# Staging of the last W2 and W1 blocks, and the order of three token tiles' chains beside the first output tiles

**Trace summary.** How to read it: one execution, slowest core, us unless ns; L and a number is a source line. 1 busy time by engine, 2 the same in 40 slices (tenths; PEclk the granted TensorE clock), 3 DMA queues, 4 the chain that set the end, 5 groups by cost and what they waited for, 6 DMA issues and landing times.

```text
span 1087.8 us, 15707 instructions; the slowest of 8 cores (1076.5 to 1087.8 us)
## 1 busy us (share of the span) xinstructions
PE 1041.5 (96%) x5536; PEld 540.4 (50%) x5536; DVE 639.7 (59%) x693; ACT 349.0 (32%) x448; POOL 248.8 (23%) x433
## 2 busy tenths in 40 slices
PE   3999999999999999999999899888999999999996
PEld 1566666666665444444444344333444444444442
DVE  2746556656655888889769896575643455320032
ACT  3633333333333343332333334013430243023200
POOL 4431223212211333243314030222221132110011
PEclk9999999999999999999999999998999999999998
DMA  9498777765587699988996689455342235210012
GB/s 209 110 194 133 119 96 124 102 99 89 81 111 138 116 152 191 223 180 189 189 246 169 208 257 293 157 162 177 97 138 97 80 105 116 74 73 20 1 59 78
DMA packets 90428, 148.10 MB, mean 136 GB/s; under 512 B 31280, under 2 KB 47664, under 8 KB 90352
## 3 DMA queue, kind: packets, MB, share of 16 engines
q1 hardware_dynamic: 41968, 98.86, 29.4%
q0 software_dynamic: 23040, 41.95, 27.1%
q10 hardware_dynamic: 25344, 6.29, 4.7%
HBM read 157.43 MB, written 25.30 MB: 168 GB/s over the span
## 4 chain that ended last, share of the span: by engine, by line
PE 76%; DMA 9%; DVE 8%; issue 3%; POOL 2%; ACT 1%; SPq 0%; DVEq 0%; POOLq 0%; ACTq 0%
PE G L704 42%; PE Hp L744 15%; PE Op L758 15%; DMA y2T<-Sb 3%; DMA S<-w 3%; PE G L686 2%; DMA HX<-w 2%; DMA xs<-xin 1%; DVE w2t L921 1%; PE T L654 1%; DVE gb L838 1%; DVE bnb L785 1%; DVE bnb L786 1%; DVE acc L847 1%; DVE S L884 1%
## 5 line engine op out<-in xcount | busy, mean ns | idle before, releaser
L704 PE MATMUL G<-y1B,wb 128*128 128x512 bf16 (+2 forms) x1344 | 280.3, 370 | 1.6 <-ACT gb L1149 1.6
L704 PE MATMUL G<-y1A,wb 128*128 128x347 bf16 (+1 forms) x1680 | 254.8, 313 | 0.1
L758 PE MATMUL Op<-w2t,h 128*128 128x512 bf16 x1024 | 223.6, 381 | 6.6 <-DVE S L948 5.3
L744 PE MATMUL Hp<-y2T,w1t 128*128 128x512 bf16 x1024 | 225.7, 383 | 4.2 <-DMA y2T<-Sb 4.2
L704 PEld LDWEIGHTS G<-y1A,wb 128*128 128x128 bf16 x1680 | 163.5, 97 | 89.5 <-issue 0.3
L704 PEld LDWEIGHTS G<-y1B,wb 128*128 128x128 bf16 x1344 | 131.2, 98 | 146.5 <-issue 1.8
L838 DVE TENSOR_TENSOR gb<-gb,v 128x2048 f32<-128x2048 f32 x60 | 137.4, 2291 | 104.4 <-ACT gb L1146 79.3
L758 PEld LDWEIGHTS Op<-w2t,h 128*128 128x128 bf16 x1024 | 100.4, 98 | 129.2 <-issue 9.9
L744 PEld LDWEIGHTS Hp<-y2T,w1t 128*128 128x128 bf16 x1024 | 101.1, 99 | 127.7 <-issue 9.6
L536 POOL DMA_DIRECT2D wb<-wg x160 | 87.5, 548 | 307.7 <-PE G L704 294.0
L847 DVE TENSOR_TENSOR acc<-acc,gb 128x1024 f32<-128x1024 f32 (+1 forms) x120 | 148.0, 1233 | 16.6 <-DVE gb L838 5.5
(11 more groups left out here) (82 smaller groups left out, 596.6 us busy)
## 6 DMA issues: line engine op xcount, KB each, us to landing
wb<-wg POOLq DMA_DIRECT2D x160, 256.0 KB, 6.5
HX<-w SPq DMA_DIRECT2D x35, 512.0 KB, 8.2
xs<-xin SPq DMA_DIRECT2D x17, 512.0 KB, 6.3
an_d<-an SPq DMA_DIRECT2D x16, 512.0 KB, 6.4
S<-xo SPq DMA_DIRECT2D x16, 512.0 KB, 4.1
S<-an_d SPq DMA_DIRECT2D x16, 512.0 KB, 5.1
x_d<-S SPq DMA_DIRECT2D x16, 512.0 KB, 3.0
S<-x_d SPq DMA_DIRECT2D x16, 512.0 KB, 3.7
```

The source lines that it names most:

```text
L704: t = e.matmul(G[g % 2][:, b * 512:b * 512 + n], wb[g % NW][:, ko * 128:(ko + 1) * 128], src[:, ko * w + c:ko * w + c + n], start=(ko == 0 ...
L744: t = e.matmul(Hp[m % 3][:, :], w1t[:, ko * H + mg * 128:ko * H + (mg + 1) * 128], y2T[b % 2][:, ko * 512:(ko + 1) * 512], start=(ko == 0) ...
L758: t = e.matmul(Op[i % 2][:, oh * 512:(oh + 1) * 512], h[:, ko * 512 + sub * 128:ko * 512 + (sub + 1) * 128], _ap(w2t, oh * 16384 + ko * 25 ...
```

**Starting point.**

| what | value |
|---|---|
| time, median of 3 runs | 1090.04 us (1089.81 to 1198.21) |
| the profiled execution's own time | 1089.59 us |
| its span, slowest core (all: 1076.5 to 1087.8 us) | 1087.8 us |
| busy: TensorE, VectorE, ScalarE, GpSimd | 1041.5, 639.7, 349.0, 248.8 us |
| chain that ended last: TensorE, DMA, VectorE | 76%, 9%, 8% of the span |
| `S<-an_d`, `S<-xo`, `S<-x_d`, 512 KB each, issue to landing (median) | 5.1, 4.1, 3.7 us |
| granted TensorE clock, mean of the slowest core | 0.991 of full speed |

**Task.**

```python
def attn(x, gate_W, value_W, gamma, beta):        # SHIFTS = (-32,-16,-4,-1,1,4,16,32), n = 9
    v = einsum('bld,ed->ble', x, value_W)
    stacked = stack([v] + [roll(v, -s, axis=1) for s in SHIFTS], axis=2)
    gates = sigmoid(einsum('bld,ed->ble', x, gate_W)).reshape(B, L, n, D)
    out = sum(stacked * gates, axis=2)
    return layernorm(out) * gamma + beta

def ffn(x, W1, b1, W2, b2, scale):                # H = 4096
    lt = x[:, 1:17]; even = lt[:, ::2]; odd = lt[:, 1::2]
    m1 = (even[:, :4, :, None] * odd[:, :4, None, :]).reshape(B, H, D)
    m2 = (even[:, 4:, :, None] * odd[:, 4:, None, :]).reshape(B, D, H)
    h = gelu(x @ (W1 + scale * m1).T + b1)        # exact gelu
    return h @ (W2 + scale * m2).T + b2

x = x + layernorm(attn(layernorm(x), ...))
x = x + layernorm(ffn(layernorm(x), ...))
```

**Change tried.** The last two W2 blocks go through `S[2]` and `an[0]` in place of `S[1]` and `S[2]`; the waits that guard these buffers follow. SyncE asks for W1 blocks 29 to 31 ahead of W2 blocks 2 and 3, for b2 and the tile `ca(5)` ahead of W2 blocks 30 and 31, and for `ca(7)`, `ca(8)`, `ca(9)` one step earlier. VectorE, GpSimd and ScalarE work on the chains of tiles 6, 7 and 8 and on the output tiles 0, 1 and 2 in another order, and `y2(5)` and `y2_turn(5)` stand later among the gelus.

```diff
--- before.py
+++ after.py
@@ -112,7 +112,7 @@
 
 
 
-W2_SEQ = [0, 1, 9, 10, 11, 4, 2, 3, 7, 8, 5, 6, 0, 1, 9, 10, 7, 8, 5, 6, 0, 1, 9, 10, 5, 6, 0, 1, 5, 6, 0, 1]
+W2_SEQ = [0, 1, 9, 10, 11, 4, 2, 3, 7, 8, 5, 6, 0, 1, 9, 10, 7, 8, 5, 6, 0, 1, 9, 10, 5, 6, 0, 1, 5, 6, 1, 5]
 W2_SLOT = [3, 5, 7, 9, 1]
 
 
@@ -298,7 +298,7 @@
                         e.wait_ge(s_yt[p % 2], yt(p))
                 else:
                     if i <= 6:
-                        e.wait_ge(s_w2u, 31 if i == 5 else 32)
+                        e.wait_ge(s_w2u, 27 if i == 5 else 32)
                     else:
                         p = i - 2
                         e.wait_ge(s_x1[p % 2], 16 * (p // 2 + 1))
@@ -364,7 +364,7 @@
 
             def load_xr(i):
                 if i == 0:
-                    e.wait_ge(s_w2u, 32)
+                    e.wait_ge(s_w2u, 31)
                 else:
                     e.wait_ge(s_out, 16 * i)
                 e.wait_ge(s_x1[i % 2], 16 * (i // 2 + 1))
@@ -433,14 +433,14 @@
                 if g == 150:
                     store_x1(3)
                 if g == 153:
-                    load_w2(2)
+                    load_w1(29)
+                    load_w1(30)
                     load_ca(4)
                     load_cx(4)
-                    load_w1(29)
-                    load_w1(30)
+                    load_w2(2)
                 if g == 155:
+                    load_w1(31)
                     load_w2(3)
-                    load_w1(31)
                 if g == 157:
                     load_w2(4)
             for i in range(5, 8):
@@ -458,29 +458,31 @@
             for i in range(17, 21):
                 load_w2(i)
             load_e(7)
-            for i in range(21, 32):
+            for i in range(21, 30):
                 load_w2(i)
+            e.wait_ge(s_w2u, 24)
+            e.dma_start(S[0][:, :], _ap(b2_d, 0, [[0, 128], [1, D]])).then_inc(s_b2, 16)
             load_ca(5)
+            load_w2(30)
+            load_w2(31)
             load_xr(0)
-            e.wait_ge(s_w2u, 32)
-            e.dma_start(S[0][:, :], _ap(b2_d, 0, [[0, 128], [1, D]])).then_inc(s_b2, 16)
             load_cx(5)
             load_ca(6)
             store_x1(5)
+            load_ca(7)
             load_cx(6)
             store_out(0)
             load_xr(1)
-            load_ca(7)
             store_x1(6)
             load_cx(7)
+            load_ca(8)
             store_out(1)
             load_xr(2)
-            load_ca(8)
             store_x1(7)
             load_cx(8)
+            load_ca(9)
             store_out(2)
             load_xr(3)
-            load_ca(9)
             for b in (1, 2):
                 i = 4 * b + 4
                 store_out(4 * b - 1)
@@ -612,11 +614,17 @@
                 r3(i + 1)
 
             chain(4)
-            chain(5)
+            r1(6)
+            r2(6)
+            r1(7)
+            r3(6)
+            r2(7)
             ro(0)
-            chain(6)
+            r1(8)
+            r3(7)
+            r2(8)
             ro(1)
-            chain(7)
+            r3(8)
             ro(2)
             for b in (1, 2):
                 ro(4 * b - 1)
@@ -992,16 +1000,26 @@
                 if i == 10:
                     step_d(5)
                     step_e(5)
-            chain(6)
+            step_a(6)
+            step_b(6)
+            step_c(6)
+            step_a(7)
+            step_d(6)
+            step_e(6)
+            step_b(7)
+            step_c(7)
             out_stats(0)
-            for i in (6, 7):
-                step_a(i + 1)
-                out_add(i - 6)
-                step_b(i + 1)
-                step_c(i + 1)
-                step_d(i + 1)
-                step_e(i + 1)
-                out_stats(i - 5)
+            step_a(8)
+            step_b(8)
+            out_add(0)
+            step_d(7)
+            step_e(7)
+            step_c(8)
+            out_stats(1)
+            step_d(8)
+            out_add(1)
+            step_e(8)
+            out_stats(2)
             out_add(2)
             for b in (1, 2):
                 i = 4 * b + 4
@@ -1091,7 +1109,7 @@
                 i = j - 1
                 e.wait_ge(s_y2, j + 1)
                 if j == 5:
-                    e.wait_ge(s_w2u, 30)
+                    e.wait_ge(s_w2u, 32)
                 if 8 <= i:
                     e.wait_ge(s_hmm, 32 * (i // 4 - 1))
                 e.dma_start_transpose(_ap(y2T[(i // 4) % 2], (i % 4) * 128, [[KO * 512, 128], [512, KO], [1, 128]]),
@@ -1208,13 +1226,19 @@
                     acc_evict(15, 0)
                 if mg == 4:
                     acc_evict(15, 1)
-                if mg == 19:
+                if mg == 24:
                     y2(5)
-            y2_turn(5)
-            for sub in range(3):
-                y2(6 + sub)
-                out_norm(sub)
-                y2_turn(6 + sub)
+                if mg == 31:
+                    y2_turn(5)
+            y2(6)
+            y2_turn(6)
+            out_norm(0)
+            y2(7)
+            y2_turn(7)
+            out_norm(1)
+            y2(8)
+            y2_turn(8)
+            out_norm(2)
             for b in (1, 2):
                 for mg in range(32):
                     gelu(b, mg)
```

**Forecast.** TensorE was taken to set the pace, stopped only by short waits, with VectorE's chain deciding from the last W2 block on. Savings of 4.16 plus about 2, minus about 1.7, gave 4.5 us less: 1085.5 us, between 1079.5 and 1092 us.

**After the run.** New time over old: 1.0092, so slower.

The changed kernel takes 1098.9 us (median, 1096.85 to 1104.58) against 1089.27 us for the kernel before in the same comparison: the ratio is 1.0092, 95% interval 1.0074 to 1.0110. It is slower by about 0.9%, where 0.4% faster was forecast. A ratio is formed from executions in which no die ran at a lower clock than the other.

A forecast was written before the change was run, and what follows sets the result against it.

The forecast's parts named there:

- the last W2 block is about where it was: Before the second output half: earlier W2 start and 2 to 4 us of added transfers nearly cancel for the last W2 block.
- about 1.7 us: Term of the sum taken off the gain for a later last W2 block.
- The price of the early b2 and tile load: At the last W2 block: two more transfers of 512 KB in front of it should cost 2 to 4 us.
- The W1 blocks asked for earlier: At the last gate group: VectorE's 4.0 us stop for a W1 block vanishes, TensorE gets 2.5 of 3.9 us back.
- The interleaving: At the first output tiles: the third tile's chain leaves the end of the last addition, so the 4.16 us wait goes whole.
- The wait of 4.16 us for the transposed tile: TensorE's wait for the next block's transposed tile, forecast to go whole.
- The 2 us: Net saving counted on VectorE's chain from the last W2 block up to the first two additions.
- The tile load at the head of VectorE's chain: A 6.11 us tile load that began VectorE's chain from the last W2 block on; forecast to land earlier.
- whose waits stay near 5 us in sum: TensorE's waits for the first two residual additions, which free an output buffer: forecast to stay near 5 us together.
- strongest way to the other side: VectorE stands at a tile load, additions 4 us later each; with 4 us W2 delay about 1094 us; no separate chance.

**Why the prediction was wrong.**

The forecast was 1085.5 us, 4.5 us faster; the kernel became 0.92% slower (interval 0.74 to 1.10%). From the first hidden tile of block 0 to that of block 1 it takes 135.5 us instead of 126.1 (medians of the cores of one profiled execution each), 9.4 us more. Undoing the parts one after the other splits that: 6.7 us for the late `y2(5)`, 3.7 us for the interleaved chains, and 1.0 us back from the changed loads, which is no more than the noise. The mean span of all cores over the executions behind the ratios gives the same picture: 8.5 us more, made of about 6.0, 3.3 and -0.7 us.

**The main cause was not in the sum at all.** ScalarE's `y2(5)` was moved from behind gelu 19 to behind gelu 24. It reads `S[4]`, into which SyncE then loads the low-rank row for the last eight W2 blocks, and W2 blocks 21 to 31 stand behind that load in SyncE's order. So on the slowest core SyncE's wait for `y2(5)` grew from 3.1 to 11.7 us, all transfers of the core stood still (DMA share 0.00 from 662 to 670 us, 0.98 before), and TensorE waited 10.92 us for the last W2 block instead of 1.35. With `y2(5)` alone put back the kernel took 1092.53 us, a ratio of 1.0006 (0.9983 to 1.0029) to the kernel before, and the 9.4 us shrank to 2.7. With `y2(5)` alone moved in the kernel before, the 126.1 us grew to 132.2 us. The failed step of the prediction is "the last W2 block is about where it was", for which its sum took off about 1.7 us: that block ended 8.5 us later (76.4 against 67.9 us after the first hidden tile). The prediction weighed the waits and transfers near the two last blocks, and never asked what waits for the one ScalarE instruction that the diff moved by five gelus.

**The price of the early b2 and tile load was about right.** 2 to 4 us were forecast for the last W2 block. With `y2(5)` in its old place it ends 1.9 us later than before (69.8 against 67.9 after the first hidden tile), and undoing these loads as well gave 2.4 us of it back. Beside the interleaving they hardly cost time in the end: without them the first addition waits that much longer, and 128.8 us pass to the next block with them or without. Over the executions behind the ratios the mean span of the cores is 1.3 us less without them, about twice its standard error, so a cost of about 1 us is possible.

**The W1 blocks asked for earlier** were forecast to end VectorE's stop of 4.0 us and to give TensorE 2.5 of 3.9 us back ahead of the last gate tile's transpose. On the slowest core the stop was 2.74 us and the gain 1.3 us (3.93 to 2.62). That wait is longer than 1.4 us on four of the eight cores before the change and on two after it, so for most cores there was little to gain. That little of it could outlast the next wait, for the last W2 block, is an argument; no run shows it.

**The interleaving was forecast to gain 4.16 us plus about 2, and cost 3.7.** The wait of 4.16 us for the transposed tile did go, as forecast. The 2 us stand in no wait that the prediction names, since it says in the same sentence that the waits for the first two additions stay near 5 us, and they were 5.3 us. The tile load at the head of VectorE's chain did land earlier, and with the old order of the chains it brought the statistics of the first output tile 3.2 us forward (13.1 us after the start of the last W2 block in place of 16.3, medians of the cores). The step that failed is "whose waits stay near 5 us in sum": with `y2(5)` back, TensorE waits 4.9 to 8.2 us for the first addition, where it waited 0 to 3.7 us in the kernel before. With the chains back in their old order as well, the kernel took 1090.89 us (ratio 0.9979, 0.9947 to 1.0011) and the time to the next block fell from 128.8 to 125.1 us. In the interleaved order VectorE takes up the second chain before the statistics of the finished output tile, and stands 1.4 to 4.2 us at a tile that SyncE, in its own order, asks for only after the last W2 block and the transpose of tile 5. The statistics begin 19.4 us after the start of the last W2 block in place of 13.1 in the old order. The prediction named this mechanism (VectorE stands at a tile load while a finished output tile waits behind it) as its strongest way to the other side, with 1094 us; it was the smaller part of the loss, and the forecast had the other sign for it. The Trainium skill, "PSUM — Partial Sum Buffer", section "Engine vs sequencer instructions", says of ScalarE, VectorE and GpSimd that "queues are strict FIFO". By that rule an instruction's place in the program fixes what can hold it up, and the traces agree: with `y2(5)` put back, the statistics of output tile 0 start only after `step_c(7)`, though by an estimate their matmuls had ended about 12 us earlier on one core (a third of the 22.57 us of 96 matmuls that began at 680.08 us there, against statistics at 699.83 us).

**The clock added to it.** Behind its wait of 10.92 us TensorE was granted 0.61 of its full clock from 697.5 to 705 us and 1.00 from 705 to 712 us, a mix of its levels 1.2 and 2.4 GHz, and the 96 matmuls there took 23.74 us where 20.88 had been enough behind a wait of 1.35 us. So the 9.6 us of longer wait on the slowest core cost 2.9 us more. The wait of 4.16 us that went had such a price too: on that core the 256 hidden matmuls behind it took 58.06 us, and 55.42 us after the change. The prediction counted waits at their own length.

What stays open: whether the loads alone, in the old order of the chains, make the kernel faster than before. The ratio 0.9979 has 1 in its interval, and 1.0 us in the traces and 0.7 us in the mean span of the cores are within noise. Open too is how much of the 3.7 us of the interleaving would be left if the transpose of tile 5 were released two W2 blocks before the last, as in the kernel before, and not only after the last.

**What to carry to other kernels.**

For every instruction that a diff moves, look up who waits for its semaphore count, on the DMA-issuing engine above all: there one wait holds every transfer that is listed behind it, whatever buffer it is for. And before chains are interleaved, write down for each instruction that frees a buffer of the bounding engine what now stands ahead of it in its own engine's order, and when the data of those come; a wait taken off the end of a stage is no gain if it comes back at its start.

**What the runs showed of the hardware.**

- One late wait in SyncE's ordered list of transfers left all DMA engines of the core idle: 1 GB/s from 662 to 670 us, where 295 GB/s had flowed in the kernel before.
- Transfers held back were only partly made up for: with `y2(5)` alone moved in the kernel before, the row was asked for 8.5 us later (39.6 to 48.1 us after the first hidden tile) and the last W2 block, 11 blocks on, still ended 5.6 us later (67.9 to 73.5).
- A short wait of TensorE was followed by a lower clock too: in the kernel before, 64 matmuls behind a wait of 3.73 us took 15.40 us at a granted 0.90, against 13.97 us for the 64 that followed at 1.00.
